# The maximum products of an attention slot: one round of four heads, or two rounds of two

### What is the reference?

```python
h = modulate(layernorm(x), shift, scale)
qkv = h @ W_qkv + b_qkv                      # 16 heads of 18 channels
attn = softmax(einsum('bhqd,bhkd->bhqk', q * hd ** -0.5, k), axis=-1)
o = einsum('bhqk,bhkd->bhqd', attn, v)
x = x + gate * (o @ W_proj + b_proj)
```

### What does the change do?

`products` takes the list of heads it is to issue. Where it was called once for four heads it is now called twice for two heads. In slots 0, 1 and 3 a projection of q or k stands between the two calls; in slot 2 they follow each other. In slot 3 of the last but one sequence of a layer, and for the first sequence of a layer, the call is as before. Within a call the order is: both heads for the first 128 queries (`lt` 0), then both for the second.

```diff
-                def products(b, g, exps_of=None):
+                def products(b, g, exps_of=None, heads=range(HJ)):
 
                     q_r, k_r = qk_hi[b % 2]
                     pe.wait_ge(s["t_qe"], (b + l * B) * 4 + (2 if g < 2 else 4))
                     for lt in range(LT):
-                        for j in range(HJ):
+                        for j in heads:
...
                     if a_ < B:
                         pe.wait_ge(s["t_nma"], t * 2 + 2)
+                        products(a_, 0, t, (0, 1))
                         qk(0, 2, BA)
-                        products(a_, 0, t)
+                        products(a_, 0, t, (2, 3))
                         qk(0, 3, BA)
...
                         qk(1, 2, BA)
+                        products(a_, 1, t, (0, 1))
                         qk(1, 3, BA)
-                        products(a_, 1, t)
+                        products(a_, 1, t, (2, 3))
...
                     if a_ < B:
-                        products(a_, 2, t)
+                        products(a_, 2, t, (0, 1))
+                        products(a_, 2, t, (2, 3))
...
                         qk(0, 1, BB)
+                        products(a_, 3, t, (0, 1))
...
                     if a_ < B:
-                        products(a_, 3, t)
+                        products(a_, 3, t, (2, 3) if n < B else range(HJ))
```

### What does the profiler show before the change?

One profiled execution on the slowest core, in us unless ns is written; L12 is line 12 of the kernel. 1 busy time (PEld: TensorE's weight loads), 2 busy tenths in 40 slices (PEclk: granted clock), 3 DMA queues, 4 the chain that ended last, 5 costly groups with the idle time before them and its releaser, 6 DMA issues.

```text
span 2107.8 us, 35003 instructions
## 1 busy us (share of the span) xinstructions
PE 1864.5 (88%) x12604; PEld 1408.2 (67%) x12604; DVE 1286.8 (61%) x3840; ACT 856.0 (41%) x1699; POOL 212.1 (10%) x176
## 2 busy tenths in 40 slices
PE   4467777678999889999998899999989999999997
PEld 2144544456676578866675788667657979889787
DVE  3676777435665556456755565566644676776764
ACT  3211111123445456334444553444445454554542
POOL 1000000010000000100000001000001233243232
PEclk8555555587999899979998999799989999999999
DMA  4411000000100020001000200010001332232230
GB/s 130 94 40 33 8 1 0 1 3 1 60 7 7 4 36 10 9 1 60 7 7 4 40 6 15 1 60 7 7 7 37 104 108 88 82 128 87 98 106 18
DMA packets 76120, 80.38 MB, mean 38 GB/s; under 512 B 39380, under 2 KB 66690, under 8 KB 75994
## 3 DMA queue, kind: packets, MB, share of 16 engines
q1 hardware_dynamic: 73114, 69.20, 11.9%
q0 software_dynamic: 2880, 9.44, 1.8%
HBM read 76.04 MB, written 2.53 MB: 37 GB/s over the span
## 4 chain that ended last, share of the span: by engine, by line
PE 75%; DVE 11%; issue 6%; ACT 3%; SPq 2%; DMA 1%; DVEq 1%; POOL 0%; ACTq 0%; POOLq 0%
PE ps L1420 14%; PE ps L1644 5%; PE ps L1646 5%; PE ps L1645 5%; PE ps L1490 5%; PE ps L1475 5%; PE ps L1412 4%; PE ps L1430 4%; PE ps L1633 3%; PE ps L1634 3%; PE ps L1635 3%; PE ps L1445 2%; PE ps L1210 2%; SPq L312 2%; PE ps L1251 2%
## 5 line engine op out<-in xcount | busy, mean ns | idle before, releaser
L1009 DVE TENSOR_REDUCE nmax<-ps 128x2 f32<-128x512 f32 x384 | 240.2, 684 | 169.6 <-PE ps L1445 169.0
L609 ACT ACTIVATE g<-ps,b_sb 128x512 f32<-128x512 f32 x216 | 149.0, 690 | 309.1 <-PE ps L1636 282.4
L1644 PE MATMUL ps<-w2h,mid_h 128*128 128x288 f32 x864 | 260.2, 301 | 0.0
L1117 DVE TENSOR_TENSOR mid_l<-g,mid_h 128x512 fp32r<-128x512 f32 x216 | 187.7, 883 | 114.1 <-ACT mid_h L610 110.7
L1645 PE MATMUL ps<-w2l,mid_h 128*128 128x288 f32 x864 | 257.2, 298 | 0.0
L1646 PE MATMUL ps<-w2h,mid_l 128*128 128x288 f32 x864 | 256.8, 297 | 0.0
L540 ACT ACTIVATE p_t<-ps 128x512 f32<-128x512 f32 x384 | 198.3, 602 | 112.3 <-PE ps L1475 112.3
L1633 PE MATMUL ps<-h_hi,w1h 128*128 128x512 f32 x432 | 174.4, 404 | 11.5 <-DVE h_hi L951 5.4
L1420 PE MATMUL ps<-h_t,wq 96*128 96x256 f32 (+1 forms) x576 | 167.8, 436 | 7.2 <-issue 3.2
L1634 PE MATMUL ps<-h_lo,w1h 128*128 128x512 f32 x432 | 171.8, 398 | 0.0
L1635 PE MATMUL ps<-h_hi,w1l 128*128 128x512 f32 x432 | 171.0, 396 | 0.0
(11 more groups left out here) (275 smaller groups left out, 3357.9 us busy)
## 6 DMA issues: line engine op xcount, KB each, us to landing
wraw<-in_L_cond_w_dram SPq DMA_DIRECT2D x17, 1296.0 KB, 6.1
wraw<-in_L_cond_w_dram SPq DMA_DIRECT2D x17, 1152.0 KB, 5.6
wraw<-in_L_cond_w_dram SPq DMA_DIRECT2D x51, 144.0 KB, 5.8
gate<-mods_scratch POOLq DMA_DIRECT2D x48, 144.0 KB, 3.2
x_sb<-in_x_dram SPq DMA_DIRECT2D x1, 2304.0 KB, 22.0
out_dram<-x_sb POOLq DMA_DIRECT2D x4, 576.0 KB, 5.1
early_sb<-in_L_cond_W_dram SPq DMA_DIRECT2D x1, 2268.0 KB
early_sb<-in_L_cond_W_ada_dram SPq DMA_DIRECT2D x1, 1944.0 KB, 16.8
```

What stands on the lines that cost most here:

```text
L609: act.activation(g32[:, m % GRING, :], ps[:, 2 + m % 3, :], ACT.Gelu_apprx_tanh, bias=bias, scale=1.0)
L1009: V.tensor_reduce(nmax[:, :, h, ONE], ps[:, BS + j, :].rearrange("p (l t) -> p l t", l=LT), AX.X, ALU.max, negate=True).then_inc(s["t_mxd" ...
L1117: V.tensor_tensor(mid_l[:, m, :], g32[:, m % GRING, :], mid_h[:, m, :], ALU.subtract).then_inc(s["m_lo"], 1)
L1644: pe.matmul(out, mid_h[:, m, ii], w2h[:, m, :], start=(m == 0), stop=False)
```

### What were the times without the change?

| | before |
|---|---|
| median of 3 runs | 2112.9 us (2111.23 to 2114.28) |
| profiled execution, its own time | 2109.7 us |
| its span in the trace | 2107.8 us |
| TensorE matmul busy (PE) | 1864.5 us, 88% |
| TensorE weight load (PEld) | 1408.2 us, 67% |
| VectorE (DVE) | 1286.8 us, 61% |
| ScalarE (ACT) | 856.0 us, 41% |
| chain that ended last, by engine | PE 75%, DVE 11%, issue 6% |

### Did it help?

Change in run time: +1.0%.

| | before | after |
|---|---|---|
| median | 2113.52 us (2111.23 to 2114.28, 4 runs) | 2136.93 us (2131.95 to 2142.6, 4 runs) |
| ratio | | 1.0105, 95% interval 1.0077 to 1.0133 |
| span of the profiled execution | 2107.8 us | 2130.0 us |
| PE busy | 1864.5 us | 1885.2 us |
| DVE busy | 1286.8 us | 1295.0 us |

What follows compares the result with a forecast made beforehand. TensorE was taken to bound the kernel where the change acts, busy 19.83 of 20 us. Separated halves 25 us, plus 4 for slot 2, minus 4 of returned waits, gave 25 us more: 2138 us, range 2121 to 2150.

Steps and rivals of the forecast that it cites:

- The split: All four attention slots over three layers: the divided products add 25 us in slots 0, 1 and 3, plus 4 in slot 2.
- the 4 us of waits: TensorE's waits on VectorE and exponentials, 12.5 us in all: products leaving earlier free the first banks earlier, returning perhaps 4 us.
- The cost of a half: Two-head round on TensorE: two sets plus leaving the narrow matmuls, some 0.40 to 0.44 us, where the whole took 0.44.
- Slots 1 and 3: Split slots with a projection between the halves: about 0.42 us more each, 21 such in slot 1, 18 in slot 3.
- The sum for the separated halves: Slots 0, 1 and 3 over three layers: 60 split slots at 0.42 us each, 25 us.
- Slot 2, where the halves touch: Halves without a way out between them: sets overlap in part, 0.12 to 0.24 us for 21 slots, 3 to 5 us.
- The way to the other side: Attention on TensorE: leaving overlaps the projection, two-head sets stream at half distance, 8 us of waits return: 2105 us; faster 0.07.

### Why was the prediction right, and which terms were off?

Forecast were 2138 us, between 2121 and 2150, slower with a chance of 0.88. Measured were 2136.93 us. The direction and the main mechanism were right. That the middle value lies so close is luck. The split was put at 29 us and cost some 35, the 4 us of waits did not return, and a higher granted clock, which the forecast did not have, gave back about as much as these two together, some 10 us.

**The main cause.** In the attention stage TensorE has no gap, 19.8 of 20 us busy before and after. The change cuts one round of narrow matmuls (32 rows of the array each, four heads side by side) into two halves of two heads with a wide projection (96 rows) between them. A half takes 0.43 to 0.44 us, as long as the whole round did (0.44), so that one such piece more is paid in slots 0, 1 and 3. With both halves put side by side, all else as in the change, the kernel took 2113.74 us against 2112.29 of the kernel before (1.0009, 0.9988 to 1.0029), and a steady sequence (the second to the sixth of a layer) took 31.46 us as against 31.44 before and 33.11 with the halves apart. So it is the separation that costs. The Trainium skill, in "TensorEngine Tiling (Array Packing)", Key Properties, states that changing the tiling mode drains TensorE, without a price. The traces fit it, with some 0.20 us for each narrow round beyond its matmuls; they show the lost time and not the draining itself.

**The cost of a half, forecast 0.40 to 0.44 us: right, and nearly for the stated reason.** The forecast took 0.12 us for each of two sets of matmuls and about 0.2 us for leaving them. In a kernel that issued the halves once, twice or three times, by slot, the distances from a half to the next work were 0.44, 0.67 and 0.91 us, which is 0.12 for each set and 0.20 fixed. But the fixed part is not all on the way out: the first two sets after the change start 0.22 us apart in place of 0.12, so half of it is paid there, and the projection starts 0.21 us after the last set.

**Slots 1 and 3 (the second and fourth group of heads of a sequence), forecast 0.42 us each: a term was left out.** They grew by 0.61 us. The forecast priced only the additional narrow round. In these slots the first half also cuts two projections apart that had stood together; they took 2.80 us in one piece and 1.50 + 1.49 in two. In slot 0 the projection follows transposes, which already were a run of their own, and there the growth was 0.44 us. The sum for the separated halves is 21 x 0.44 + 21 x 0.61 + 18 x 0.61 = 33 us, where 25 were forecast. In the first sequence of a layer slot 0 grew by 0.95 us, because the first half now waits there for exponentials (1.0 us in the first layer, where the projection had waited 0.78 us for VectorE) and then takes 0.83 us.

**Slot 2, where the halves touch, forecast 3 to 5 us in all: nothing.** In a steady sequence it took 7.67 us before and after. The forecast supposed that sets of two heads one behind the other overlap only in part. They overlap fully when they stand in different row groups.

**The 4 us of waits that were to come back: not there.** The waits of TensorE for maxima stayed at 6.7 and 3.1 us; its wait for exponentials ahead of the products grew from 2.7 to 5.2 us, and a wait of a projection for VectorE, 2.4 us, went. VectorE waited 57 us less for products, without effect.

**What came back instead: the clock.** The steady and the first sequences add up to some 35 us (33 from the slots, some 1.5 from that slot 0), but the attention of the three layers grew by only 19.6 us in the profiled executions. In the third slot of a layer's first sequence TensorE stalls for 1.5 us, and before the change its granted clock stood at the lower level, 1.2 of 2.4 GHz, for 17 to 20 us behind that stall. In the profiled execution of the changed kernel it did so for 17 us in the first layer, 7 in the third and 3 in the second; the next slot took 15.25, 8.91 and 10.55 us in the three layers, where it had taken 15.18, 15.11 and 13.60. That is 9.2 us less in this slot alone, although the split adds 0.61 to each; the slot of the stall took 1.9 us less in the three layers, and the last two sequences of the layers some 2 us less than the split alone would give. Together these are the 15 us between 35 and 19.6.

The timed executions say the same. The mean granted clock was 0.870 to 0.875 in the four of the changed kernel, and 0.862 to 0.869 in 32 of the kernel before. Span times mean clock, an estimate of the span at full clock throughout, rose from 1827 to 1862 us. So of 35 us that the split costs some 10 came back by the clock, and some 25 were measured.

That the split itself raises the clock is not shown. With the first sequences left as before and only the others split, that slot took 15.20, 8.89 and 8.80 us, and with the first sequences alone split 8.90, 15.53 and 9.43. Sixteen transposes ahead of each layer, with unsplit products, gave 8.30, 8.29 and 15.06, raised the clock to 0.868 to 0.876, and made the kernel faster by 0.4% (ratio 0.9935 to 0.9985). The Trainium skill, in "TensorE: Matmul & The Clock Gate", What's actually happening, says that the window over which the chip watches TensorE's activity is free-running and does not start again with the kernel. That one code gave from 8.90 to 15.53 us in its three layers fits it. But two profiles of the unchanged kernel gave long stretches in all six cases, and one with the halves side by side in all three, so chance in each execution is not the whole account. What sets the length stays open.

**The way to the other side**, a split that is nearly free and 8 us of waits returned, had its conditions refuted: the fixed 0.20 us of a narrow round are paid each time, and the waits came to no less in all.

### What carries over to other kernels?

When TensorE has no gap, count the runs of narrow matmuls (here 32 rows each) and of wide ones as if each were one more instruction: here each additional narrow round between wide ones cost 0.2 us beyond its matmuls, and cutting a run of projections in two another 0.2. Starting a consumer earlier is worth something only where its result ends somebody's wait; 57 us less waiting on VectorE left TensorE's waits for its maxima at 6.7 and 3.1 us. And before a difference under 1% is given a cause, compare the steady part of the loop: 28 of the 30 steady sequences of the two kernels repeated within 0.03 us here, while the slot behind one stall moved by 6 us from layer to layer with the same code. Where only times are at hand, put the mean granted clock beside each: span times clock repeated within 5 us about its mean for each kernel, where the spans of one kernel differed by up to 20.

### What did the runs show of the hardware that was not expected?

- Narrow matmuls issued as heads 0, 1, 0, 1, 2, 3, 2, 3 took as long as 0, 1, 2, 3, 0, 1, 2, 3: 0.45 against 0.44 us. In the first order heads 2 and 3 started within 0.02 us of heads 0 and 1, ahead of the second matmuls of those, which were issued before them. The order among row groups didn't matter at this depth.
- In the second layer the same 1.49 us stall was followed by some 20 us at a granted clock of 0.50, with TensorE busy for 5.00 of 5.00 us in window after window, and by none in a kernel that differs only in 16 transposes ahead of each layer's attention. Added work of 3.4 us in the first layer (462.54 to 465.98 us, at a granted clock of 0.50) came with a kernel 8.3 us faster.
- A run of matmuls of one shape pays some 0.2 us beyond them, half behind its first start and half at its end: in projections the starts are 0.22 us apart inside, 0.32 behind the first and 0.31 at the end; in narrow rounds 0.12, 0.22 and 0.21.
